# First stage of an eight-core transformer kernel: one value projection spread by one-hot weights, clears on ScalarE, scans that read PSUM, powers on GpSimd

## What was changed

The values are projected once into channels and copied to SBUF; the eight spreads multiply that copy by a one-hot matrix built from the identity. The product of values and keys is written back into its PSUM bank, and the scan reads it there. GpSimd no longer clears vpair[0] and kpair; ScalarE does. Each norm's inverse deviation is one GpSimd power in place of eight steps on VectorE. TensorE gets more warm-up matmuls, and the order of GpSimd's weight splits moves. The buffers la_e (spread weights) and la_v lie in vpair[1]; la_w holds three blocks in place of two, and the tiles of la_kv, ln_t and ln_s go.

```diff
-            keep_warm(8)
+            keep_warm(12)
...
             mm.then_inc(la_q_full, 1)
+            pe.matmul(b_o[1][:], la_w[:, 2, :], la_x, start=True, stop=True).then_inc(la_v_full, 1)
...
                 if m == 0:
-                    pe.wait_ge(la_wc, 2)
+                    pe.wait_ge(la_e_made, 1)
+                    pe.wait_ge(la_vc, 1)
...
                 if m >= len(SPREAD):
-                    pe.wait_ge(la_kv_done, m - len(SPREAD) + 1)
-                pe.matmul(SPREAD[m % len(SPREAD)][:], la_wv[:, m, :], la_x, start=True, stop=True).then_inc(la_spread, 1)
+                    pe.wait_ge(la_scanned, m - len(SPREAD) + 1)
+                pe.matmul(SPREAD[m % len(SPREAD)][:], la_e[:, m, :], la_v, start=True, stop=True).then_inc(la_spread, 1)
...
+            pe.matmul(b_sim[:], ident[:], zero[:].broadcast_to([P, 512]), start=True, stop=False, skip_group_check=True).then_inc(sim_opened, 1)
+            keep_warm(6)
             rows_to_channels(0)
-            pe.matmul(b_sim[:], ident[:], zero[:].broadcast_to([P, 512]), start=True, stop=False, skip_group_check=True).then_inc(sim_opened, 1)
+            keep_warm(2)
...
         def _(act):
+            def clear(buf, dims):
+                flat = buf[:].rearrange(dims)
+                act.activation(flat, zero[:].broadcast_to(flat.shape), ACT.Copy).then_inc(zeroed_act, 1)
+
+            act.wait_ge(ident_loaded, 16)
+            columns = ident[:].rearrange("p (h m) -> p m h", m=LH)
+            for half in range(2):
+                ms = slice(half * LH // 2, (half + 1) * LH // 2)
+                ins = act.activation(la_e[:, ms, :].rearrange("p m (h l) -> p m h l", l=LH),
+                                     columns[:, ms, :].unsqueeze(3).broadcast_to([P, LH // 2, HEADS, LH]), ACT.Copy)
+            ins.then_inc(la_e_made, 1)
             act.wait_ge(la_wt, 1)
             wt = b_sim[:, 0:3 * P].rearrange("p (m n) -> p m n", m=3)
-            act.activation(la_w, wt[:, 0:2, :], ACT.Copy).then_inc(la_wc, 1)
+            act.activation(la_w, wt, ACT.Copy).then_inc(la_wc, 1)
...
-            wv = wt[:, 2, :].rearrange("p (h m) -> p m h", m=LH)
-            for half in range(2):
-                ms = slice(half * LH // 2, (half + 1) * LH // 2)
-                ins = act.activation(la_wv[:, ms, :].rearrange("p m (h l) -> p m h l", l=LH),
-                                     wv[:, ms, :].unsqueeze(3).broadcast_to([P, LH // 2, HEADS, LH]), ACT.Copy)
-            ins.then_inc(la_wc, 1)
...
+            act.wait_ge(la_v_full, 1)
+            act.activation(la_v, b_o[1][:], ACT.Copy).then_inc(la_vc, 1)
...
-            act.wait_ge(zeroed, 1)
+            act.wait_ge(zeroed, 2)
+            clear(vpair[0], "p w s m d -> p (w s m d)")
+            clear(kpair, "p m s n -> p (m s n)")
             act.wait_ge(la_summed, LH)
             act.wait_ge(la_z_dve, len(Z_DVE))
-            act.activation(la_room, zero[:].broadcast_to(la_room.shape), ACT.Copy).then_inc(zeroed_act, 1)
+            clear(vpair[1], "p w s m d -> p (w s m d)")
...
-            pool.memset(vpair[0][:].rearrange("p w s m d -> p (w s m d)"), 0.0)
-            pool.memset(kpair[:].rearrange("p m s n -> p (m s n)"), 0.0).then_inc(zeroed, 1)
...
+            def invert_deviations(done, i0, n):
+                pool.wait_ge(ln_varied, done)
+                pool.wait_ge(zeroed, 1)
+                pool.tensor_tensor(ln_r[:, i0:i0 + n], ln_v[:, i0:i0 + n], power[:].broadcast_to([P, n]), ALU.pow).then_inc(ln_inverted, 1)
+
+            invert_deviations(1, 0, TILES)
+            split_first(0, 3)
...
-            split_first(0, 2)
...
             rotary_scaled(0)
-            split_first(2, CHUNKS)
+            split_first(3, 5)
+            for b in range(NB):
+                invert_deviations(2 + b, NT * b, NT)
+            split_first(5, CHUNKS)
...
-                link(dve.tensor_scalar(ln_v[:, tiles], stat2[:, tiles, 1], EPS_LN, None, ALU.add))
-                for k in range(RSQRT_OPS):
-                    link(rsqrt(k, ln_v[:, tiles], ln_t[:, tiles], ln_s[:, tiles], ln_r[:, tiles]))
+                norms[0] += 1
+                dve.tensor_scalar(ln_v[:, tiles], stat2[:, tiles, 1], EPS_LN, None, ALU.add).then_inc(ln_varied, 1)
+                dve.wait_ge(ln_inverted, norms[0])
...
-                if m >= LA_RING:
-                    dve.wait_ge(la_scanned, m - LA_RING + 1)
-                dve.tensor_tensor(la_kv[m % LA_RING], SPREAD[m % len(SPREAD)][:], la_k, ALU.mult).then_inc(la_kv_done, 1)
+                kv = SPREAD[m % len(SPREAD)][:]
+                dve.tensor_tensor(kv, kv, la_k, ALU.mult).then_inc(la_kv_done, 1)
...
-                dve.tensor_tensor_scan(la_sc[m % LA_RING], la_carry, la_kv[m % LA_RING], 0.0, ALU.mult, ALU.add).then_inc(la_scanned, 1)
+                dve.tensor_tensor_scan(la_sc[m % LA_RING], la_carry, SPREAD[m % len(SPREAD)][:], 0.0, ALU.mult, ALU.add).then_inc(la_scanned, 1)
```

More of the change, by code:

```diff
@@ L251, in build @@
         la_room = vpair[1][:].rearrange("p w s m d -> p (w s m d)")
-        la_wv = la_room[:, 0:LH * P].rearrange("p (m n) -> p m n", m=LH)
+        la_e = la_room[:, 0:LH * P].rearrange("p (m n) -> p m n", m=LH)
+        la_v = la_room[:, 2 * LH * P + 2 * TOKENS:2 * LH * P + 3 * TOKENS]
         la_wout = la_room[:, LH * P:2 * LH * P].rearrange("p (m n) -> p m n", m=LH)
@@ L255, in build @@
         la_w_rows = w1[1][:, 0:3 * P].rearrange("p (m n) -> p m n", m=3)
-        la_w = wo[1][:].rearrange("p a b -> p (a b)")[:, 0:2 * P].rearrange("p (m n) -> p m n", m=2)
-        la_carry = wo[1][:].rearrange("p a b -> p (a b)")[:, 2 * P:2 * P + TOKENS]
+        la_w = wo[1][:].rearrange("p a b -> p (a b)")[:, 0:3 * P].rearrange("p (m n) -> p m n", m=3)
+        la_carry = wo[1][:].rearrange("p a b -> p (a b)")[:, 3 * P:3 * P + TOKENS]
         la_x, la_qn, la_k = qn[:, 0, :], qn[:, 1, :], sq[:, 0, :]
-        la_kv = [buf[:, i, :] for buf in (Pr, On) for i in range(2)]
         la_sc, la_z = ([buf[:, 4 * i:4 * i + 4, :].rearrange("p m n -> p (m n)") for buf in bufs for i in range(2)] for bufs in (qT, OT))
@@ L265, in build @@
         stat2 = sb("stat2", [P, TILES, 2])
-        ln_v, ln_t, ln_s, ln_r = (sb(n, [P, TILES]) for n in ("ln_v", "ln_t", "ln_s", "ln_r"))
+        ln_v, ln_r = (sb(n, [P, TILES]) for n in ("ln_v", "ln_r"))
         x_loaded, ident_loaded, const_loaded = sem("x_loaded"), sem("ident_loaded"), sem("const_loaded")
@@ L279, in build @@
         la_wt, la_wc = sem("la_wt"), sem("la_wc")
+        ln_varied, ln_inverted = sem("ln_varied"), sem("ln_inverted")
         ln_normed, ln_tr, la_xc = sem("ln_normed"), sem("ln_tr"), sem("la_xc")
         la_k_full, la_q_full = sem("la_k_full"), sem("la_q_full")
+        la_e_made, la_v_full, la_vc = sem("la_e_made"), sem("la_v_full"), sem("la_vc")
         la_q_shift, la_q_exp, la_q_summed, la_q_soft, la_q_tr = (
@@ L449, in _ @@
             sp.wait_ge(zeroed, 2)
-            sp.wait_ge(zeroed_act, 1)
+            sp.wait_ge(zeroed_act, 3)
             for unit in range(UNITS):
@@ L808, in _ @@
                     pool.memset(XS[i][b][:, 0:1], 0.0)
-                pool.memset(x1s[b][:, 0:1], 0.0)
+                ins = pool.memset(x1s[b][:, 0:1], 0.0)
+            ins.then_inc(zeroed, 1)
             for i in range(2):
@@ L919, in rsqrt @@
                 return dve.scalar_tensor_tensor(y, t, 1.5 * CUBIC, y, ALU.add, ALU.mult)
+            norms = [0]
             def row_norm(i0, n, done):
```

## The computation

```python
def _layernorm(x, axis=-1, eps=1e-05):
    m = jnp.mean(x, axis=axis, keepdims=True)
    v = jnp.var(x, axis=axis, keepdims=True)
    return (x - m) / jnp.sqrt(v + eps)

def _L0_attn_ref(x, w, w_out):               # H = 16 heads, L = 8
    q, k, v = jnp.split(jnp.matmul(x, w.T), 3, axis=2)
    ...
    k_exp = jnp.exp(k * scale) + 1e-06
    k_norm = jnp.cumsum(k_exp, axis=0)
    qs = jax.nn.softmax(q * scale, axis=-1) / k_norm
    def step(carry, args):
        qs_t, k_t, v_t = args
        carry = carry + k_t[..., :, None] * v_t[..., None, :]
        y_t = jnp.einsum('bhl,bhlm->bhm', qs_t, carry)
        return (carry, y_t)
    _, y = jax.lax.scan(step, init, (qs, k_exp, v))
    ...
    return jnp.matmul(y, w_out)

x = x + _L0_attn_ref(_layernorm(x), L0_attn_w, L0_attn_w_out)
x = x + _L0_ffn_ref(_layernorm(x), ...)
```

## Where the time went without the edit

| what | value |
|---|---|
| time, median of 3 runs | 485.83 us (485.73 to 486.27) |
| the profiled execution: its time, span of its slowest core | 485.92 us, 483.7 us |
| busy over the span: PE, DVE, ACT, POOL | 92%, 89%, 81%, 67% |
| PE busy by slices of 12.1 us, in tenths | 4 8 5 6 6 6 9 9 9 ... |
| granted TensorE clock, same slices, in tenths | 8 7 9 7 5 8 9 9 9 ... |
| TensorE's warm-up matmuls after the weight transposes | 7.50 to 9.12 us |
| first key projection on TensorE starts | 14.90 us |
| one GpSimd power, 128x1 (L871, 24 times) | 0.57 us median |
| low half of the first unit's input (L880) starts on GpSimd | 54.47 us |

### Profiler output for the unedited kernel

The page is one execution under the profiler, slowest core; times in us unless marked ns, Lnnn a source line. Parts: engine busy times, 40 slices in busy tenths (PEclk is TensorE's granted clock), DMA queues, the critical chain, the costliest instruction groups (busy, mean ns, idle before and its releaser), DMA issues.

```text
span 483.7 us, 14822 instructions; the slowest of 8 cores (481.4 to 483.7 us)
## 1 busy us (share of the span) xinstructions
PE 442.8 (92%) x5299; PEld 368.0 (76%) x5299; DVE 431.1 (89%) x977; ACT 390.0 (81%) x741; POOL 322.1 (67%) x347
## 2 busy tenths in 40 slices
PE   4856669999999999999999999999999999999985
PEld 4436446788788878788887888888898788888874
DVE  6698889999999999999999999999999999999643
ACT  1401457899899999899998999998899999989951
POOL 7158367798749679746977686797488778556500
PEclk8797589999999999999999999999999999999998
DMA  7300332243613344521635232337126213311300
GB/s 213 125 1 1 136 77 78 62 121 89 188 30 90 79 124 115 159 57 36 167 88 168 52 91 67 104 89 215 32 62 154 70 35 80 85 36 50 90 2 22
DMA packets 22311, 42.83 MB, mean 89 GB/s; under 512 B 4960, under 2 KB 8160, under 8 KB 21472
## 3 DMA queue, kind: packets, MB, share of 16 engines
q1 hardware_dynamic: 22240, 41.90, 31.2%
HBM read 17.65 MB, written 0.26 MB: 37 GB/s over the span
## 4 chain that ended last, share of the span: by engine, by line
PE 41%; DVE 28%; issue 16%; ACT 13%; POOL 1%; DMA 1%; DVEq 0%; ACTq 0%; POOLq 0%
PE b_proj L576 5%; PE b_pv L600 4%; PE b_sim L549 4%; PE b_c L616 4%; DVE ropes L1017 3%; PE b_o L576 3%; PE b_proj L640 3%; DVE mx L1041 2%; DVE XS L1089 2%; DVE x1s L1066 2%; DVE rsq_x L1029 2%; DVE ropec L1016 2%; PE b_o L563 2%; PE b_c L576 2%; ACT sq L728 2%
## 5 line engine op out<-in xcount | busy, mean ns | idle before, releaser
L857 POOL TENSOR_TENSOR qn<-ropec,ropes 128x512 f32<-128x512 f32 x96 | 122.1, 1289 | 8.2 <-DVE ropes L1017 7.4
L862 POOL TENSOR_TENSOR qn<-qn,rinv 128x512 f32<-128x512 f32 x96 | 98.3, 1047 | 10.1 <-DVE rinv L919 8.7
L1023 DVE TENSOR_REDUCE ss<-sq 128x8 f32<-128x512 f32 x96 | 63.3, 679 | 4.3 <-ACT sq L728 4.1
L880 POOL TENSOR_TENSOR xs_lo<-XS,xs_hi 128x128 fp32r<-128x128 f32 x24 | 11.1, 461 | 74.0 <-ACT xs_hi L723 74.0
L818 POOL TENSOR_TENSOR wqkv_lo<-wqkv,wqkv_hi 128x512 fp32r<-128x512 f32 x36 | 46.0, 1287 | 11.7 <-ACT wqkv_hi L691 11.7
L549 PE MATMUL b_sim<-kpair,qT 128*32 128x128 f32 x1536 | 51.4, 274 | 2.0 <-issue 2.0
L600 PE MATMUL b_pv<-vpair,PT 128*32 128x130 f32 x1536 | 52.5, 276 | 0.1
L600 PEld LDWEIGHTS b_pv<-vpair,PT 128*32 128x32 f32 x1536 | 39.6, 108 | 12.5 <-issue 12.4
L549 PEld LDWEIGHTS b_sim<-kpair,qT 128*32 128x32 f32 x1536 | 40.8, 109 | 6.7 <-issue 6.4
L616 PE MATMUL b_c<-OT,wo 128*128 128x128 f32 x352 | 44.4, 279 | 0.1
L616 PEld LDWEIGHTS b_c<-OT,wo 128*128 128x128 f32 x352 | 41.0, 191 | 4.0 <-ACT OT L772 3.9
(11 more groups left out here) (193 smaller groups left out, 1224.7 us busy)
## 6 DMA issues: line engine op xcount, KB each, us to landing
vpair<-Vt SPq DMA_DIRECT2D x144, 130.0 KB, 2.4
wqkv<-Wqkv SPq DMA_DIRECT2D x6, 1536.0 KB, 7.1
vpair<-Vt SPq DMA_DIRECT2D x72, 65.0 KB, 2.1
wo<-Wo SPq DMA_DIRECT2D x6, 512.0 KB, 3.9
w<-W SPq DMA_DIRECT2D x6, 341.0 KB, 4.7
w<-W SPq DMA_DIRECT2D x6, 192.0 KB, 5.6
vpair<-w_out SPq DMA_DIRECT2D x1, 512.0 KB, 7.1
qks<-qk_scale SPq DMA_DIRECT2D x6, 64.0 KB, 8.0
```

Of the source, the lines that this page charges most:

```text
L857: pool.tensor_tensor(qn[:, c, :], ropec[:, n, :], ropes[:, n, :], ALU.add).then_inc(rope_added.sem, 1)
L862: pool.tensor_tensor(heads8(qn[:, c, :]), heads8(qn[:, c, :]), rinv[:, 8 * c:8 * c + 8].unsqueeze(2).broadcast_to([P, 8, DH]), ALU.mult).t ...
L1023: dve.tensor_reduce(ss[:, 8 * c:8 * c + 8], heads8(sq[:, c % 2, :]), AX.X, ALU.add).then_inc(summed.sem, 1)
```

## A guess before measuring

In the first 55 us no engine is full; one chain through VectorE, TensorE, ScalarE and GpSimd sets the end. Gains 4.0 + 4.5 + 2 - 0.5 = 10 us give 475.8 us, range 472.5 to 479.5.

## On the chip

New time over old: 0.9838, so faster.

The kernel after takes 477.86 us, median of 8 runs (477.45 to 478.74), against 485.85 us before: a ratio of 0.9838, 95% interval 0.9828 to 0.9849, 8.0 us less. In some executions the cores of one die run at a lower granted clock and end later; these are left out of every comparison, so the medians of the experiments are those of two to four executions each, against 486.03 us for the kernel before on the same chip.

What follows compares the result with a forecast made beforehand.

Steps and rivals of the forecast that it cites:

- the first norm: Start of ln_v to ln_x: clears on ScalarE and one GpSimd power cut 6.03 us to about 1.0; gain 4.0 us.
- the scans: Scans beside GpSimd's multiplication: second input from PSUM returns 1.92 us to about 1.25; seven at about 0.65 gain 4.5 us.
- the second norms: Later norms: two 1.2 us steps beside GpSimd's weight splits go, but the powers queue on GpSimd; gain 2 us.
- a third weight split ahead of the query softmax: GpSimd's early splits: the third may hold up the query softmax; minus 0.5 us.
- the power would replace eight steps cheaply: First norm: one GpSimd power, 0.57 us in the table, takes the place of VectorE's eight steps.
- The added value projection: Additional projection of the values: runs while VectorE does its reciprocal, so costs nothing.

## Review

### Why the prediction was right about the gain, and which terms were off

The forecast was 475.8 us, 10 us less than before, from four terms: 4.0 for the first norm, 4.5 for the scans, 2 for the second norms, minus 0.5 for a third weight split ahead of the query softmax. Measured were 477.86 us and 8.0 us less, inside the range of 472.5 to 479.5. The direction and the two main mechanisms, the clear and the scans, held. The powers on GpSimd cost time where they were to save it, the split ahead of the softmax cost more than forecast, and two effects had no term: a faster start of TensorE and the spread of the cores. That the total came this near is in part luck, as these errors point both ways.

**The main cause of the gain is that VectorE no longer waits for GpSimd in two places.** With only the two clears moved from GpSimd to ScalarE, the old kernel fell from 486.03 to about 483.0 us; with only the scans put back to SBUF, the new kernel rose from 477.86 to 482.42. By these medians the two are 3.0 and 4.6 us, beside a gain of 8.0 (3.2 and 4.3 by the ratios to the kernel before). The account is not closed by that. In runs of their own the powers and the early splits each cost 1.3 us, so if the parts add up, about 3 us of gain came from what no run isolated; the faster start of TensorE, described below, is the part of it that the traces show.

- *First norm: the clear of kpair on GpSimd held a 128x4 addition on VectorE for over 4 us.* Held. The addition went from 4.42 to 0.17 us, also with the clears alone moved. In the old trace it ended 0.02 us after the clear did (10.23 against 10.21 us). On six of the eight cores it had ended 0.02 or 0.03 us after the clear before that one, and the next VectorE instruction was held for 3.87 us in its place; so these were blocked and not slowed. The term of 4.0 us fits the start of the key projection, 4.9 us earlier on the slowest core and 4.3 averaged over the cores; moving the clears alone gave 3.0 us of time. The Trainium skill's page "SBUF — State Buffer", section "Who interferes with whom", says that a VectorE instruction in a two-port mode and a GpSimd instruction share a port pair by an exclusive lock, and names `tensor_scalar` as one that can take it. This case's trace agrees in that the held instructions, both of that kind, ended with the clears; in which mode they ran no row shows.
- *That the power would replace eight steps cheaply, at 0.57 us.* Failed. That figure was for one column; the power took 1.02 us on 128x4 and 0.70 on 128x2. From the addition to the normalised rows it is still the shorter way, 1.31 us against 1.79 with the steps in the first norm. But the powers of the second norms stand in GpSimd's queue ahead of its last weight split, and the low half of the input stands behind that: with the steps back in both norms the kernel took 476.59 us, 1.3 less. What had made the steps look dear was the neighbour on GpSimd.
- *Seven scans would lose 0.65 us each.* Held: six went from 1.92 to 1.21 us and the last from 1.47, together 4.5 us; the loop steps every 1.71 us for 2.42, and undoing it cost 4.6 us. The same section of the Trainium skill says that a VectorE instruction with two SBUF inputs contends with a GpSimd instruction that reads SBUF. The trace agrees: GpSimd's multiplication took 1.26 or 1.27 us in both kernels, and the scan beside it took 1.92 us with both inputs in SBUF and 1.21 with the second in PSUM.
- *The added value projection would cost nothing, because it runs while VectorE does its reciprocal.* No cost is seen, but the reason was wrong. On the slowest core it ran from 11.82 to 12.84 us, beside VectorE's running sums of the keys; the reciprocal began at 14.75. The stretch from the key projection to the first product of values and keys did not grow.
- *TensorE's start had no term.* That stretch shrank on all eight cores, from between 9.99 and 10.10 us to 9.14 or 9.15, as the key projection itself took 1.10 us in place of 1.93 to 2.05. The change also has more warm-up matmuls ahead of it; no run changed these alone, so their part is open.
- *Second norms: 2 us.* The stretch from the residual addition to the low half of the input did shrink, from 7.75 to 6.14 us, but not through the powers: with the eight steps it is 5.37. GpSimd was done with its splits when the steps came (40.76 against 40.92 us).
- *Minus 0.5 us for the third split.* Too small. On the slowest core GpSimd began to multiply 2.8 us after the sums were inverted (19.22 to 22.03), because the splits waited for ScalarE and ScalarE for the weights' load. With all three early splits behind that multiplication the kernel took 476.55 us, 1.3 less. A run with only the third one moved was not made.
- *That all cores would gain alike* was assumed without being said. Before, the clear held the key projection of all eight cores to 14.72 to 14.90 us; after it they start when their loads come, and the time is that of the slowest. From the timelines of the changed kernel (one execution; starts and span in us):

| core | transposes of w_in | key projection | weight splits on GpSimd | low half of input | span |
|---|---|---|---|---|---|
| 7 | 6.24 | 8.84 | 15.00 | 42.40 | 471.0 |
| 4 | 6.32 | 9.25 | 15.55 | 42.94 | 472.1 |
| 2 | 7.73 | 10.36 | 16.45 | 43.85 | 472.8 |
| 0 | 7.88 | 11.70 | 17.80 | 45.20 | 474.1 |
| 3 | 7.86 | 11.92 | 18.01 | 45.41 | 474.2 |
| 6 | 7.89 | 10.52 | 18.31 | 46.14 | 475.2 |
| 5 | 8.22 | 10.85 | 18.89 | 46.42 | 475.4 |
| 1 | 7.07 | 9.99 | 18.35 | 45.71 | 475.5 |

Core 7 gained 12.6 us on its own span (483.6 to 471.0), the mean of the cores 9.3, the slowest 8.2. Which core is late differs: in the execution of 478.74 us core 7 is the last, with 476.9 us. The order of the loads was not changed in a run, so how much of this spread it would return is open. That the two corrections of 1.3 us add up was not run either.

### What to carry to other kernels

Where a tiny VectorE instruction takes microseconds, look first for the GpSimd instruction that ends with it, before the VectorE work is moved or shortened: here taking the neighbour away gave 3.0 us, and once it was gone, replacing the work gave nothing. A VectorE scan with two SBUF inputs beside GpSimd was freed here by leaving one input in PSUM (1.92 to 1.21 us), where the bank could be held that long. When a fixed wait at the start went, the next wait was a load, at another time on each core, and work put into GpSimd's queue ahead of a critical step inherited that load's arrival (up to 2.33 us).

### What the runs showed that was not expected

GpSimd gained too where VectorE's scans moved to PSUM. Its four rotary tables took from 41.36 to 45.75 us before and from 34.41 to 36.51 after, 4.4 and 2.1 us; with the scans back in SBUF the first took 1.37 us again, against 0.46.

TensorE's pace split the cores. Eight warm-up matmuls behind the weight transposes took 1.83 us on core 0, 1.92 on core 3 and 1.06 on the other six. The windows of the trace of the changed kernel for core 0 (stretch, length, busy us of PE, PEld, DVE, ACT, POOL, granted clock, DMA share, GB/s):

```profile
0.00:6.00 6.00, 4.77 (x24) 4.58 (x24) 1.58 (x10) 2.43 (x3) 3.06 (x15) 1.00 0.49 126
6.00:8.00 2.00, 0.12 (x1) 0.15 (x2) 1.67 (x8) 0.00 (x0) 0.24 (x1) 1.00 0.98 295
8.00:10.00 2.00, 2.00 (x12) 2.00 (x12) 0.00 (x0) 0.49 (x1) 0.00 (x0) 0.58 1.08 327
```

Core 0 had stood for 2.06 us until w_in came; then the granted clock fell to 0.58, mostly the 1.2 GHz level. On core 3 it fell to 0.51 after 2.18 us. Core 5 stood for 1.69 us and kept 1.00. So cores 0 and 3 need 3.8 and 4.1 us from the transposes to the key projection, the others 2.6 to 2.9: a late load cost them over a microsecond twice, once in waiting and once in TensorE's pace.

The kernel before was slower there on every core: the key projection took 1.93 to 2.05 us, the changed kernel's 1.10 or 1.11. The granted clock does not show all of it. From 14 to 16 us of the kernel before it reads 0.50 on three cores but 1.00 on the other five, where the projection took as long.
